# Splitting of expert weights to GpSimd, copies of selectors and of q and k to ScalarE, and the identifiers' transfer to ScalarE's queue

**Profile.** The page is one execution under the profiler, slowest core; times in us unless marked ns, Lnnn a source line. Parts: engine busy times, 40 slices in busy tenths (PEclk is TensorE's granted clock), DMA queues, the critical chain, the costliest instruction groups (busy, mean ns, idle before and its releaser), DMA issues.

```text
span 120.3 us, 3339 instructions; the slowest of 8 cores (119.5 to 120.3 us)
## 1 busy us (share of the span) xinstructions
PE 111.1 (92%) x1201; PEld 100.8 (84%) x1201; DVE 99.2 (82%) x333; ACT 64.7 (54%) x172; POOL 58.1 (48%) x69
## 2 busy tenths in 40 slices
PE   6999699998999999989999999999999998999930
PEld 6978489997899999989999998899788797999620
DVE  0886989889999669989997999997999989193891
ACT  4016097487554496844564739443575658944410
POOL 8724140400102629960049997995596785010150
PEclk9999999999999999999999999999999999999998
DMA  1899999998999940000000000000000000000002
GB/s 21 154 268 297 302 260 311 320 278 248 286 263 285 298 121 8 0 0 0 0 5 0 0 5 0 3 3 5 0 0 5 0 3 0 5 0 0 5 22 65
DMA packets 10176, 11.57 MB, mean 96 GB/s; under 512 B 1360, under 2 KB 6800, under 8 KB 10032
## 3 DMA queue, kind: packets, MB, share of 16 engines
q1 hardware_dynamic: 10016, 11.33, 33.3%
q10 hardware_dynamic: 144, 0.03, 0.2%
HBM read 11.10 MB, written 0.26 MB: 94 GB/s over the span
## 4 chain that ended last, share of the span: by engine, by line
PE 31%; DVE 15%; issue 5%; ACT 3%; DVEq 0%; ACTq 0%
PE bank L1181 5%; PE bank L1081 5%; DVE mx L749 3%; PE bank L1195 3%; DVE w_in L741 3%; PE bank L1129 2%; PE bank L1171 2%; PE bank L1263 2%; PE bank L1150 2%; PE bank L1151 1%; DVE st L531 1%; PE bank L1202 1%; DVE w_in L789 1%; ACT L843 1%; DVE mean_var L534 1%
## 5 line engine op out<-in xcount | busy, mean ns | idle before, releaser
L873 ACT ACTIVATE hid<-bank,cols 128x128 f32<-128x128 f32 (+1 forms) x96 | 30.5, 407 | 22.7 <-PE bank L1069 17.3
L1081 PE MATMUL bank<-w_in,hid 128*128 128x128 f32 x256 | 32.0, 278 | 0.5 <-DVE x L657 0.4
L1081 PEld LDWEIGHTS bank<-w_in,hid 128*128 128x128 f32 x256 | 30.0, 192 | 1.2 <-issue 1.0
L383 POOL TENSOR_TENSOR rstd<-var_eps,minus_half 128x1 f32<-128x1 f32 (+1 forms) x17 | 11.3, 667 | 36.5 <-DVE var_eps L537 20.6
L395 POOL TENSOR_TENSOR bias<-bias,mask_f 128x512 f32<-128x512 f32 x16 | 20.7, 1325 | 6.7 <-DVE mask_f L673 6.7
L1067 PE MATMUL bank<-hs_hi,w_parts 128*128 128x128 bf16 (+1 forms) x86 | 18.2, 238 | 0.0
L1069 PE MATMUL bank<-hs_lo,w_parts 128*128 128x128 bf16 (+1 forms) x86 | 18.2, 238 | 0.0
L1068 PE MATMUL bank<-hs_hi,w_parts 128*128 128x128 bf16 (+1 forms) x86 | 18.2, 238 | 0.0
L421 POOL TENSOR_TENSOR w_in<-w_in,mx 128x512 f32<-128x512 f32 x16 | 16.4, 1042 | 3.7 <-DVE mx L749 3.7
L895 ACT ACTIVATE pT<-bank 128x512 f32<-128x512 f32 x16 | 9.4, 599 | 8.2 <-PE bank L1181 6.9
L657 DVE SCALAR_TENSOR_TENSOR x<-bank,gate,x 128x128 f32<-128x128 f32 x32 | 10.3, 343 | 2.3 <-PE bank L1081 1.3
(11 more groups left out here) (218 smaller groups left out, 220.6 us busy)
## 6 DMA issues: line engine op xcount, KB each, us to landing
w_in<-in_w SPq DMA_DIRECT2D x7, 512.0 KB, 9.5
mats<-in_later_mats SPq DMA_DIRECT2D x1, 1552.0 KB, 9.1
w_in<-in_w SPq DMA_DIRECT2D x2, 256.0 KB, 5.3
x<-in_x SPq DMA_DIRECT2D x2, 128.0 KB, 6.0
rows<-in_rows SPq DMA_DIRECT2D x1, 256.0 KB, 8.7
out<-w_parts SPq DMA_DIRECT2D x4, 64.0 KB, 1.6
mats<-in_style_mats SPq DMA_DIRECT2D x1, 224.0 KB, 4.4
mats<-in_first_mats SPq DMA_DIRECT2D x1, 148.0 KB, 5.0
```

Of the source, the lines that this page charges most:

```text
L383: pool.tensor_tensor(rstd[k][:, at], var_eps[k][:, at], minus_half[:, at], ALU.pow).then_inc(s[f"rstd{k}"], 1)
L873: last = act.activation(hid[:, m % HID_RING, at], banks[HIDDEN[m % 2]][:, at], ACT.Relu, bias=col("exp_b1", e * FC + PER_BANK[t] * p + c))
L1081: last = pe.matmul(tiles_of(Y, t, e % TOGETHER[t] * N[t])[:, b, :], hid[:, m % HID_RING, c0:c0 + S], w_in[:, 1, e, c * D:(c + 1) * D], sta ...
```

**Old kernel.**

- time, median of 3 runs: 122.06 us (121.82 to 122.72)
- profiled execution: 122.24 us
- span of its slowest core: 120.3 us (the eight cores: 119.5 to 120.3)
- TensorE busy: 111.1 us (92%)
- VectorE busy: 99.2 us (82%)
- ScalarE busy: 64.7 us (54%)
- GpSimd busy: 58.1 us (48%)
- chain that ended last, by engine: PE 31%, DVE 15%, issue 5%, ACT 3%
- granted TensorE clock, mean of the cores: 0.989 to 0.998 of full

**Computes.**

```python
# per batch, x is 128 tokens x 128 features; four parts one after the other
h = norm_over_tokens(layer_norm(x)) * gamma[id] + beta[id]        # gamma, beta from a small network of the identifier
gates = top2(softmax(h @ router_w))                               # 8 experts
x = x + sum_e gates[e] * (relu(h @ exp_w1[e] + b1[e]) @ exp_w2[e] + b2[e])   # FF = 512, all 8 experts are computed
x = relu(x + dt * (second_derivatives(B * x) / 2 - gradients(A * x)))
x = layer_norm(x) * (1 + scale(t)) + shift(t)                     # scale, shift from sin/cos of the time step, silu, W_ada
q, k, v = x @ Wq + bq, x @ Wk + bk, x @ Wv + bv                   # 16 heads of 8
p = softmax(where(mask, -inf, q @ k.T / sqrt(8) + attention_bias))
x = x + (p @ v) @ Wo + bo
x = x + gelu2(layer_norm(x) * g2 + beta2 @ W1 + b1) @ W2 + b2
x = layer_norm(x + adapter(x, expert_W[id]))                      # 128 -> 32 -> 32 -> 128, matrix chosen by an identifier
```

**Change tried.** Six of the eight subtractions that make the low halves of w1 go from VectorE to GpSimd (experts 2 to 7). The eight copies that make the selectors, the three copies of the transposed gates, and those four of the eight copies of spread q and k that VectorE made all go to ScalarE. The identifiers' transfer leaves the head of SyncE's queue and goes behind the columns' transfer on ScalarE's. The lists of all four engines are new. The warm-up products are still 113 in number.

```diff
@@ -45,6 +45,7 @@
 PI_LO = TWO_PI - PI_HI - PI_MID
 WARM = 128
 HID_RING, SC_RING, PT_RING = 8, 8, 4
+LOW_DVE = 2
 
 ACROSS = (3,)
 
...
@@ -76,51 +77,51 @@
 
 ORDERS = {
...
+        warm.86 warm.83 warm.72 warm.17 warm.65 warm.2 warm.38 warm.5 warm.46 warm.7 warm.107 warm.42 warm.25 warm.49 warm.21 warm.64 warm.69
+        warm.110 warm.56 warm.18 warm.61 warm.27 warm.63 warm.34 warm.78 warm.6 warm.44 warm.26 warm.106 warm.23 warm.40 joined embed warm.9 warm.93
...
     "act": """
-        embed joined split.0 split.1 softplus first.0.0.0 first.0.0.1 split.2 split.3 gates.0 first.0.1.0 first.0.1.1 first.0.2.0 first.0.2.1
-        split.4 first.0.3.0 first.0.3.1 split.5 split.6 first.0.4.0 gates.1 split.7 first.0.4.1 first.0.5.0 first.0.5.1 first.0.6.0 first.0.6.1
-        first.0.7.0 first.0.7.1 first.1.0.0 gates.2 tables.0 angles first.1.1.0 first.1.2.0 first.1.3.0 tables.1 first.1.4.0 first.1.5.0 first.1.6.0
...
-        norm3.0 norm3.1 tables.2 cxT.3 norm3.2 ffn1.0 ffn1.1 ffn1.2 norm3.3 x3T.0 x3T.1 ffn1.3 down.0 down.1 x3T.2 x3T.3 down.2 down.3""",
+        embed joined split.0 split.1 softplus first.0.0.0 first.0.0.1 split.2 first.0.1.0 gates.0 first.0.1.1 first.0.2.0 gateT.0 split.3 split.4
+        split.5 first.0.2.1 first.0.3.0 split.6 split.7 first.0.3.1 first.0.4.0 first.0.4.1 gates.1 gateT.1 first.0.5.0 first.0.5.1 first.0.6.0
+        selectors first.0.6.1 first.0.7.0 first.0.7.1 gates.2 tables.0 angles first.1.0.0 first.1.1.0 gateT.2 first.1.2.0 first.1.3.0 first.1.4.0
+        first.1.5.0 first.1.6.0 first.1.7.0 first.2.0.0 high_qk.0.0 high_qk.0.1 sel.0.0 sel.0.1 first.2.1.0 first.2.2.0 first.2.3.0 first.2.4.0
...
     "dve": """
-        ids stats0.0 angles.0 ids2.0 squares norm0.0 hyper1 ids2.1 style1 stats1.0 double split.0 softplus slope.0 style.0 low.0 split.1 stats0.1
-        stats0.2 gates1.0 norm0.1 norm0.2 split.2 gates2.0 weigh.0.0 stats1.1 gateT.0 split.3 slope.1 style.1 weigh.0.1 bias2.0 angles.1 split.4
-        angles.2 angles.3 split.5 weigh.0.2 gates1.1 low.1 gates2.1 stats1.2 weigh.0.3 split.6 split.7 slope.2 style.2 gateT.1 weigh.0.4 adapter.0
-        adapter.1 weigh.0.5 mask adapter.2 weigh.0.6 bias2.1 gates1.2 gates2.2 weigh.0.7 gateT.2 products.0 adapter.3 mix.0 weigh.1.0 weigh.1.1
-        low.2 step.0 stats2.0 weigh.1.2 weigh.1.3 norm2.0 selectors ada cond_x.0 ff_split.0 weigh.1.4 weigh.1.5 ff_split.1 bias2.2 low_qk.0.0
...
-        stats4.2 stats4.3 norm4.1 norm4.2 norm4.3""",
+        stats0.0 ids norm0.0 squares hyper1 style1 stats1.0 split.0 softplus double slope.0 style.0 low.0 split.1 stats0.1 stats0.2 norm0.1 gates1.0
+        norm0.2 gates2.0 weigh.0.0 weigh.0.1 stats1.1 bias2.0 stats1.2 slope.1 style.1 weigh.0.2 gates1.1 gates2.1 weigh.0.3 slope.2 style.2 low.1
+        low.2 weigh.0.4 ff_split.0 angles.0 angles.1 angles.2 angles.3 weigh.0.5 bias2.1 gates1.2 gates2.2 weigh.0.6 ids2.0 ids2.1 mask adapter.0
+        weigh.0.7 adapter.1 products.0 weigh.1.0 weigh.1.1 mix.0 adapter.2 step.0 stats2.0 weigh.1.2 weigh.1.3 ada norm2.0 weigh.1.4 weigh.1.5
+        cond_x.0 adapter.3 low_qk.0.0 bias2.2 low_qk.0.1 weigh.1.6 weigh.1.7 vee.0 adapter_bias ff_split.1 products.1 add.0 add.1 max.0 max.1
...
     "pool": """
-        pads.1 constants.0 constants.1 root0.0 root1.0 pads.0 root0.1 adapter root0.2 root1.1 root1.2 mask.0 mask.1 products.0 mask.2 mask.3 mask.4
-        mask.5 mask.6 root2.0 products.1 mask.7 mask.8 mask.9 mask.10 mask.11 mask.12 mask.13 root2.1 shift.0 shift.1 shift.2 mask.14 shift.3
...
+        pads.1 constants.0 constants.1 pads.0 root0.0 root1.0 root0.1 root0.2 split.2 split.3 split.4 root1.1 split.5 root1.2 split.6 split.7
+        products.0 mask.0 mask.1 mask.2 mask.3 mask.4 root2.0 adapter mask.5 mask.6 mask.7 mask.8 mask.9 mask.10 products.1 shift.0 mask.11 mask.12
+        root2.1 shift.1 mask.13 mask.14 shift.2 shift.3 shift.4 shift.5 products.2 shift.6 shift.7 root2.2 residual.0 shift.8 shift.9 residual.1
+        shift.10 shift.11 mask.15 shift.12 residual.2 shift.13 shift.14 shift.15 root3.0 root3.1 root3.2 root3.3 root4.0 root4.1 root4.2 root4.3""",
 }
 
...
@@ -327,7 +328,6 @@
         @block.sync
         def _(sync):
 
-            sync.dma_start(ids[:, :, :].rearrange("p a b -> p (a b)"), x_in["ids"].partition_broadcast(128)).then_inc(s["in_ids"], 16)
             sync.dma_start(mats[0:SE, 0:SUBJ + SH], x_in["style_mats"][0:SE, 0:SUBJ + SH]).then_inc(s["in_style"], 16)
             sync.dma_start(x[:, group(0), :], x_in["x"][group(0)].rearrange("b s d -> s b d")).then_inc(s["in_x0"], 16)
             sync.dma_start(mats[:, SUBJ + SH:NSTYLE], x_in["style_mats"][:, SUBJ + SH:NSTYLE]).then_inc(s["in_style2"], 16)
...
@@ -414,6 +414,12 @@
                 pool.tensor_tensor(wtmp[:, :, :], mat("ident", p=A)[:, 0:A].unsqueeze(1).to_broadcast([A, B, A]),
                                    invalid[:, :].unsqueeze(2).to_broadcast([A, B, A]), ALU.mult).then_inc(s["wtmp"], 1)
 
+            def split(e):
+
+                pool.wait_ge(in_w[0][e // 2], 16)
+                pool.wait_ge(s["w1_hi"], e + 1)
+                pool.tensor_tensor(w_parts[:, 1, e, :], w_in[:, 0, e, :], w_parts[:, 0, e, :], ALU.subtract).then_inc(s["w1_rest"], 1)
+
             def shift(u):
 
                 pool.wait_ge(s["mx"], u + 1)
...
@@ -626,11 +632,6 @@
                 chain(dve.reciprocal(grec[:, h], gsum[:, h]))
                 dve.tensor_tensor(gate[:, h, :], chosen[:, 1, h, :], grec[:, h].unsqueeze(2).to_broadcast([128, SIZES[t], E]), ALU.mult).then_inc(s["gate"], 1)
 
-            def gateT_copy(t):
-                dve.wait_ge(s["gT"], t + 1)
-                dve.wait_ge(s["gate_pad"], 1)
-                dve.tensor_copy(gateT[0:E, group(t), :], banks[LOGIT][0:E, GATE_T:GATE_T + N[t]].rearrange("e (b s) -> e b s", s=S)).then_inc(s["gateT"], 1)
-
             def bias2(t):
 
...
@@ -657,17 +658,6 @@
                     last = dve.scalar_tensor_tensor(x[:, g, :], tiles_of(Y, t, e % TOGETHER[t] * N[t])[:, b, :], gate[:, g, e:e + 1], x[:, g, :], ALU.mult, ALU.add)
                 last.then_inc(s["y_acc"], 1)
 
-            def selectors():
-
-                dve.wait_ge(s["pool_const"], 3)
-                dve.wait_ge(s["in_mats"], 16)
-                heads = mat("ident").rearrange("p (j r d) -> p r j d", j=UB, r=UH)
-                for k, blocks in enumerate((((0, 1), (2, 3)), ((0, 2), (1, 3)))):
-                    for part in range(2):
-                        for c in blocks[part]:
-                            last = dve.tensor_copy(chooser[:, k, part, :, :, c, :], heads)
-                last.then_inc(s["selectors"], 1)
-
             def mask():
...
@@ -716,12 +706,6 @@
                 dve.scalar_tensor_tensor(qk_lo[:, k, tokens(t)], projected(t, k), col(("bq", "bk")[k]), qk_hi[:, k, tokens(t)],
                                          ALU.add, ALU.subtract).then_inc(s["qk_lo"], 1)
 
-            def sel(t, k):
-
-                for j in range(UH // SPREAD[t]):
-                    if copy_of(t, k, j) % 2:
-                        copy_heads(dve, dve.tensor_copy, t, k, j, "qk_dve")
-
             def vee(t):
                 dve.wait_ge(s["v_mm"], t + 1)
...
@@ -735,7 +719,8 @@
                 dve.wait_ge(s["s_mm"], u + 1)
                 dve.wait_ge(s["masked"], u + 1)
                 if u == 0:
-                    dve.wait_ge(s["w1_lo"], E)
+                    dve.wait_ge(s["w1_lo"], LOW_DVE)
+                    dve.wait_ge(s["w1_rest"], E - LOW_DVE)
                 if u >= SC_RING:
                     dve.wait_ge(s["pT_mm"], u - SC_RING + 1)
                 dve.scalar_tensor_tensor(sc[:, u % SC_RING, :], banks[SCORE[u % 2]][:, :], 1.0 / math.sqrt(HD),
...
@@ -884,8 +869,7 @@
             def sel(t, k):
 
                 for j in range(UH // SPREAD[t]):
-                    if copy_of(t, k, j) % 2 == 0:
-                        copy_heads(act, lambda to, of: act.activation(to, of, ACT.Copy), t, k, j, "qk_act")
+                    copy_heads(act, lambda to, of: act.activation(to, of, ACT.Copy), t, k, j, "qk_act")
 
             def probsT(u):
 
...
@@ -927,17 +911,34 @@
                 act.wait_ge(s["tail_pad"], 1)
                 act.activation(hd[0:A, b, :], banks[TAIL[b]][0:A, 0:S], ACT.Gelu, bias=col("down_b")[0:A]).then_inc(s["hd"], 1)
 
+            def selectors():
+
+                act.wait_ge(s["pool_const"], 3)
+                act.wait_ge(s["in_mats"], 16)
+                heads = mat("ident").rearrange("p (j r d) -> p r j d", j=UB, r=UH)
+                for k, blocks in enumerate((((0, 1), (2, 3)), ((0, 2), (1, 3)))):
+                    for part in range(2):
+                        for c in blocks[part]:
+                            last = act.activation(chooser[:, k, part, :, :, c, :], heads, ACT.Copy)
+                last.then_inc(s["selectors"], 1)
+
+            def gateT_copy(t):
+                act.wait_ge(s["gT"], t + 1)
+                act.wait_ge(s["gate_pad"], 1)
```

(86 more changed lines are left out.)

**Estimate beforehand.** It took TensorE, busy throughout, and VectorE, nearly full between 60 and 80 us, to share the bound. Sum: 122.06 - 1.4 + 0.6 - 0.3 - 0.4 + 0.3 = 120.9, near 120.8 us; range 119.0 to 122.6.

**After the run.** Slower: a run takes 9.7% more time than it did.

The changed kernel takes 133.99 us (132.67 to 135.09, 4 runs) beside 122.11 us (121.82 to 122.72) before: ratio 1.0966, 95% interval 1.0857 to 1.1075. A median is of all runs of a kernel; a ratio leaves out those in which one die, or the whole run, was clearly slower than the kernel's fastest (two of the four here).

What follows compares the result with a forecast made beforehand.

Steps and rivals of the forecast that it cites:

- the first conversion of the identifiers: At the kernel's start on VectorE: it takes 1.82 us, and VectorE no longer begins with it.
- The start: First transfers: identifiers leave the head of SyncE's queue, x arrives earlier and its statistics come first; 0.4 us gained.
- The relief of VectorE: Selectors, gate copies, low halves and spread copies take about 9 us off VectorE's 99.2; relief over later groups gains 0.3 us.
- a forecast gain of 1.3 us in all: Whole kernel: all counted terms together, from 122.06 us to 120.9, near 120.8 us.
- The largest term: Ahead of the first bias addition: two q and k copies save 1.4 us, less 0.6 for four in a row on ScalarE.
- The 0.3 us put back for late low halves: Gate copies and low halves alternate on ScalarE and GpSimd, so first.0.3 may come late; 0.3 us lost.
- The strongest way to the other side: GpSimd's weight halves delay its roots (groups 1, 2) and TensorE's first products, 0.7 us at three experts: 123.2 us.

**Why the prediction was wrong.**

The prediction was 120.8 us, slightly faster. The measured 133.99 us lies far outside its range, on the other side.

- **The main cause had no term in the sum.** The prediction added work to GpSimd and counted nothing for what GpSimd's instructions do to VectorE's beside them. VectorE's normalisation of the first group ahead of attention meets a run of six mask additions on GpSimd (each adds the mask to 512 columns of the attention bias), and one 128x128 tile takes 7.55 us instead of 0.34 us, on all eight cores; TensorE idles 5.99 us and then runs at half its clock for 4 us. The change to GpSimd's list made them meet: before, GpSimd was idle there. Moving one GpSimd product of 0.39 us from ahead of those additions to behind them brought the time from 1.0966 to 1.0318 of before, which is (1.0966 - 1.0318) x 122.1 = 7.9 us. In the kernel before, with nothing changed but six mask additions put directly behind the reciprocal root that the normalisation needs, the time was 130.5 us beside 122.36 us. There each VectorE instruction waited for one addition at most, and TensorE idled 2.2 and 4.0 us.
- **What the prediction read wrongly.** It took the first conversion of the identifiers, 1.82 us in the trace of before, for the price of that instruction. It takes 0.16 us after. In the trace of before it began at 3.57 us and ended at 5.39 us, and GpSimd's clearing of the selectors ran from 3.56 to 5.36 us: it was being held. On seven of the eight cores it began between 3.54 and 4.99 us, took 0.40 to 1.85 us and ended at 5.39 us; on core 3 it began at 3.39 us, ahead of the clearing, and took 0.26 us. A product on VectorE that takes 0.67 us in its other instances took 1.79 us in the same trace, beside mask additions. The rows of GpSimd and of that product, from the timeline of before:

```profile
3.56 1.80 POOL L368 MEMSET chooser<- 128x2048 bf16 x1
...
45.61 6.73 POOL L395 TENSOR_TENSOR bias<-bias,mask_f 128x512 f32<-128x512 f32 x5
45.64 1.79 DVE L494 TENSOR_TENSOR chosen_w<-expert_w,picks 32x512 f32<-32x512 f32 x1
```

They priced the meeting of the two engines, and the prediction took no price from either. The Trainium skill, SBUF — State Buffer, section "Who interferes with whom", states that GpSimd shares a pair of SBUF ports with VectorE, and that whoever issues first has it "for the whole instruction" where the VectorE instruction is in a two-port mode. It also states that a VectorE instruction with two inputs in SBUF contends with a GpSimd instruction that reads SBUF, and that one with at most one such input, outside those modes, does not contend. Waits of one addition (tiles of up to 1.31 us, sums over four columns of 1.2 us, lines that read PSUM not held) agree with it; the tile of 7.55 us began before GpSimd's run and was held for six instructions, and there the measurement decides.
- **The start was forecast as a gain of 0.4 us, and it was a loss on half the cores.** The identifiers' transfer leaving the head of SyncE's queue was to bring x in earlier. On four cores it did: VectorE begins on x at 4.78 to 4.91 us (before: 5.55 to 5.78 us), and the first expert product starts at 12.65 to 12.91 us (before: 13.20 to 13.68 us). On the other four the first transfers stand still from 3 to 5 us, TensorE idles 1.7 to 2.2 us, its granted clock falls to 0.50, and the product starts at 17.93 to 18.82 us. Before, three cores also moved almost nothing, but until about 4 us, and it cost them nothing: the loss is in where the standstill lies. The time is that of the slowest core, so the loss counts and the gain does not. With the identifiers' queue and TensorE's first stages put back, the time was 128.82 us, ratio 1.0515: (1.0966 - 1.0515) x 122.1 = 5.5 us. In one of its four runs one core still had the figures of a late start (130.2 us at a mean clock of 0.924). The transfer's move alone, in the kernel before, gave 124.37 us; with the move alone undone in the kernel after, 131.97 us, since the new TensorE list also waits there for a later transfer.
- **The relief of VectorE shows in the time, but not by the step that was counted.** With the small product moved, the cores that start on time have spans of 118.0 to 118.2 us beside 119.5 to 120.3 us before, 1.3 to 2.3 us less, against a forecast gain of 1.3 us in all. The two losses add to 13.4 us of the measured 11.9 us, which leaves about 1.5 us for the rest of the change; a kernel with both losses undone was not run, and each loss is known to about 1.5 us only, so this remainder is worked out, not measured, and shows little more than a sign. The largest term was 1.4 less 0.6 us for the copies of the first group's spread q and k. In that kernel the four copies on ScalarE alone took 2.06 us from the first to the end of the last, and the four shared by the two engines took 2.01 us before (core 0 of both), so this step gave nothing. That the total is near the spans is luck; which parts of the new lists made the gain no run separates. The 0.3 us put back for late low halves does not show either: TensorE has no wait for them in the trace of after.
- **The strongest way to the other side was named wrongly.** It was to be GpSimd's low halves holding up its roots and TensorE's first products by 0.7 us three times. They took 1.15 us each, as estimated, and TensorE waited for none of them; the losses lie elsewhere.

Open: why one tile is held for six additions. It happened when VectorE's first tile began 0.1 us before GpSimd's run, in three kernels on all cores (after, and after with the identifiers or the whole start put back); where the run began 0.14 or 0.26 us before the first tile, each tile waited for one addition. Which step of the hand-over does that, no run here shows. Why the transfers stand still on some cores, and on different ones from run to run, is open too, and so is what TensorE's new order costs by itself with the identifiers' transfer left on ScalarE's queue.
